# Two heads at once in the halves of TensorE's array, and two chunks in the first recurrence

**Profiler page.** One profiled execution on the slowest core, in us unless ns is written; L12 is line 12 of the kernel. 1 busy time (PEld: TensorE's weight loads), 2 busy tenths in 40 slices (PEclk: granted clock), 3 DMA queues, 4 the chain that ended last, 5 costly groups with the idle time before them and its releaser, 6 DMA issues.

```text
span 4114.1 us, 62688 instructions; the slowest of 8 cores (4103.5 to 4114.1 us)
## 1 busy us (share of the span) xinstructions
PE 3739.6 (91%) x19712; PEld 1656.1 (40%) x19712; DVE 2353.1 (57%) x3584; ACT 1732.4 (42%) x2907; POOL 875.1 (21%) x1642
## 2 busy tenths in 40 slices
PE   6589999899998999989999899989999899999977
PEld 2133434334443344433344344433444344443433
DVE  3564664555655556555666466564666645666443
ACT  2243443435444353543444444344544435443432
POOL 2012122221212212122221222222121221212111
PEclk9679999999999999999999999999999999999988
DMA  9358667795867958679696776979577695867657
GB/s 187 67 72 145 90 106 122 113 171 79 125 126 114 174 78 134 116 117 168 102 159 98 138 124 101 160 111 166 93 115 138 106 170 85 121 108 117 109 91 138
DMA packets 268763, 499.42 MB, mean 121 GB/s; under 512 B 27504, under 2 KB 44144, under 8 KB 267424
## 3 DMA queue, kind: packets, MB, share of 16 engines
q0 software_dynamic: 242320, 444.77, 70.2%
q1 hardware_dynamic: 26128, 50.64, 3.8%
HBM read 889.63 MB, written 33.55 MB: 224 GB/s over the span
## 4 chain that ended last, share of the span: by engine, by line
PE 78%; DVE 10%; issue 5%; ACT 5%; DMA 1%; DVEq 0%; POOL 0%; ACTq 0%; POOLq 0%
PE ps L603 29%; PE ps L620 13%; PE ps L531 5%; PE ps L673 4%; PE ps L468 4%; PE ps L659 3%; PE ps L645 3%; PE ps L440 3%; PE ps L490 3%; PE ps L641 2%; PE ps L646 2%; DMA sb<-ws 1%; PE ps L555 1%; PE ps L643 1%; ACT sb L1153 1%
## 5 line engine op out<-in xcount | busy, mean ns | idle before, releaser
L603 PE MATMUL ps<-sb 128*128 128x512 bf16 x5632 | 1268.1, 383 | 62.2 <-ACT sb L1056 29.1
L338 POOL DMA_DIRECT2D sb<-wm x1088 | 581.4, 539 | 2050.7 <-PE ps L603 898.8
L603 PEld LDWEIGHTS ps<-sb 128*128 128x128 bf16 x5632 | 541.2, 98 | 743.9 <-issue 135.5
L620 PE MATMUL ps<-sb 128*128 128x512 bf16 x2816 | 769.8, 380 | 20.7 <-DVE sb L868 20.7
L881 DVE TENSOR_REDUCE sb<-ps 128x1 f32<-128x640 f32 (+4 forms) x512 | 379.2, 741 | 415.0 <-PE ps L646 413.4
L1139 ACT ACTIVATE sb<-ps,sb 128x512 bf16<-128x512 f32 x352 | 242.4, 689 | 864.9 <-PE ps L603 864.4
L1145 ACT ACTIVATE sb<-ps,sb 128x640 f32<-128x640 f32 (+4 forms) x512 | 373.4, 729 | 551.2 <-DVE sb L881 551.0
L868 DVE SCALAR_TENSOR_TENSOR sb<-ps,sb 128x512 bf16<-128x512 f32 x352 | 262.1, 746 | 553.3 <-ACT sb L1139 552.7
L468 PE MATMUL ps<-sb 128*128 128x512 bf16 x1536 | 341.4, 381 | 45.1 <-DMA sb<-ws 28.9
L1153 ACT COPY sb<-ps 128x640 bf16<-128x640 bf16 (+4 forms) x512 | 316.5, 618 | 32.6 <-PE ps L659 32.5
L890 DVE TENSOR_SCALAR sb<-sb 128x640 bf16<-128x640 f32 (+4 forms) x512 | 264.9, 517 | 88.7 <-DVE sb L886 81.2
(11 more groups left out here) (93 smaller groups left out, 3938.5 us busy)
## 6 DMA issues: line engine op xcount, KB each, us to landing
sb<-wm POOLq DMA_DIRECT2D x960, 256.0 KB, 5.7
sb<-ws POOLq DMA_DIRECT2D x256, 256.0 KB, 5.3
sb<-wa POOLq DMA_DIRECT2D x256, 256.0 KB, 5.0
sb<-wm POOLq DMA_DIRECT2D x128, 192.0 KB, 5.1
sb<-x SPq DMA_DIRECT2D x8, 2048.0 KB, 17.7
x1sp<-sb SPq DMA_DIRECT2D x8, 2048.0 KB, 23.9
sb<-x1sp POOLq DMA_DIRECT2D x8, 2048.0 KB, 17.8
y<-sb SPq DMA_DIRECT2D x32, 512.0 KB, 11.9
```

What stands on the lines that cost most here:

```text
L338: eng.dma_start(out=ring[i % RING][:, 0:n], in_=src[:, 0:n]).then_inc(s_ring[i % RING], 16)
L603: mm = eng.matmul(bank(2 * (j % 2) + o), w[:, t * 128:(t + 1) * 128], hb[:, t, :], start=t == 0, stop=t == 7)
L620: mm = eng.matmul(bank(ht % 2), w[:, jj * 128:(jj + 1) * 128], h3[:, j, :], start=j == 0, stop=j == NJ - 1)
```

**Starting point.**

| | before |
|---|---|
| time, median of three runs | 4117.51 us (lowest 4113.47) |
| the profiled execution | 4115.67 us, span 4114.1 us |
| TensorE busy, matmuls | 3739.6 us, 91% of the span |
| VectorE busy | 2353.1 us, 57% |
| ScalarE busy | 1732.4 us, 42% |
| chain that ended last, by engine | PE 78%, DVE 10%, issue 5%, ACT 5%, DMA 1% |
| granted TensorE clock, mean of the slowest core | 0.967 |

**Reference program.**

```python
# gated recurrence, then layer norm
f = tanh(x @ Wf.T); w = sigmoid(x @ Wi.T); wc = w * silu(x @ Wv.T)
state = f_t * state + wc_t                      # along the sequence
x = layernorm(x + silu(states) @ Wo.T)
# two transformer layers, then layer norm
for l in range(2):
    q, k, v = split(shift_token(x) @ wqkv[l])   # 8 heads of 64
    q, k = rotary_xpos(l2norm(q) * qs, l2norm(k) * ks)
    # windows of 512 keys: a query sees its own window and the one before,
    # masked to i - 512 <= j <= i
    x = x + softmax(q k^T + mask) v @ wo[l]
    h = layernorm(shift_token(x)) * lg + lb
    a, g = split(h @ w1[l] + b1)                # hidden 2730
    x = x + (a * gelu(g)) @ w2[l] + b2
x = layernorm(x)
```

**Modification.** An even and an odd head now form a pair: 16 pairs for 32 units, four query blocks within each pair of heads. The scores of the two heads use rows 0 to 63 and 64 to 127 of the array in turn. VectorE adds the mask in PSUM; the exponential writes bfloat16 and isn't scaled. The transposes are unchanged, but copied to a tile that holds all query blocks of a head. The value products of two heads use the two column halves, up to 512 columns at a time, and a second product of the same form with a tile of ones gives the sums; VectorE takes their reciprocal and scales the output. The down product has one PSUM bank instead of two there. In the first slot the gates of chunks 0 and 1 alternate and share the weights; the second slot has no recurrence.

```diff
+S_LN = {k: PARTS[k + 1][1] for k in range(-1, NS - 1) if PARTS[k + 1][0] == 0}
+S_OF = {k: c for k, c in S_LN.items() if c != 1}
+S_AT = {k: [(q, nt) for nt in range(8) for q in ((0, 1) if c == 0 else (c,))] for k, c in S_OF.items()}
+NSTEP = NP + 2
+W2_IN = ((5, 6), (5, 6), (4, 4), (3, 4), (3, 4)) * 3 + ((5, 6), (5, 6), (0, 22))
...
+        def simm(k, p):
...
+            th, ri = p // 4, p % 4
+            if p:
+                for e in range(2):
+                    eng.wait_ge(s_ex, n_ex[k, p - 1, e])
...
+            for i, (k0, c0, c1) in enumerate(runs):
+                for e in range(2):
+                    p0 = 64 * e
+                    mm = eng.matmul(sims(k, p, e)[:, c0:c1], q_bf[p0:p0 + 64, th, ri * 128:(ri + 1) * 128],
+                                    kbuf[l][p0:p0 + 64, th, k0:k0 + c1 - c0], start=True, stop=True)
...
+        def over_keys(k, th, out, sem_, lhs):
+
+            blocks = (4, 3, 2, 1, 0, 5, 6, 7) if PARTS[k + 1][1] % 4 else (4, 5, 6, 7)
+            for i in blocks:
+                q0, q1 = max(i - 4, 0) * 128, min(i + 1, 4) * 128
+                for e in range(2):
+                    mm = eng.matmul(bank(out, 64 * e, 64 * e + 64, q0, q1), lhs(i, e), pt[th % 2][e][:, i, q0:q1],
+                                    start=i == 4, stop=i == 7)
...
+        def sums(k, th):
+            over_keys(k, th, 1, s_su, lambda i, e: one)
...
# TensorE, the attention of a slot
+                for s in range(NSTEP):
...
+                    for half, n in enumerate(W2_IN[s]):
+                        if half == 0:
+                            if s < NP:
+                                simm(k, s)
+                        elif s % 4 == 1 and s >= 5:
+                            av(k, (s - 5) // 4)
+                        if 1 <= s <= NP:
+                            turn(k, s - 1, half)
+                        if half and s >= 6 and (s % 4 == 2 or s == NSTEP - 1):
+                            sums(k, (s - 5) // 4)
+                        if k in K_M:
+                            for i in range(done, done + n):
+                                w2(k, i)
+                            done += n
...
# VectorE
+        def soft(k, p, e):
...
+            eng.tensor_tensor(ends[0], ends[0], ends[1], OP.add).then_inc(s_mk, 1)
+            eng.wait_ge(s_mk, n_mk[k, p, e])
+            eng.reduce_max(sm[2 * (p % 2) + e][:, 0:1], sims(k, p, e), axis=AX, negate=True).then_inc(s_mx, 1)
...
+        def o_out(k, th, i):
...
+            eng.reciprocal(o_r[:, c0:c1], bank(1, c0=c0, c1=c1)).then_inc(s_rc, 1)
+            eng.wait_ge(s_rc, n_rc[k, th, i])
+            eng.tensor_tensor(o_bf[:, th, c0:c1], bank(7, c0=c0, c1=c1), o_r[:, c0:c1], OP.mult).then_inc(s_ob, 1)
...
# ScalarE
+            eng.activation(att[i][:, 0:width(k, p)], sims(k, p, e), AF.Exp, bias=sm[i][:, 0:1]).then_inc(s_ex, 1)
...
+                    if 1 <= s <= NP:
+                        turned(k, s - 1, 0)
+                        turned(k, s - 1, 1)
+                    if s < NP:
+                        soft(k, s, 0)
+                        soft(k, s, 1)
```

More of the change, by code:

```diff
@@ L27 @@
 WIN = 512
-NU = 32
+NP = 16
 NEG = np.float32(-3.0e38)
@@ L153, in build_program @@
     prm = take(144 * 4)
+    one = take16(64)
     eps = take(32)
@@ L167, in build_program @@
     m_t = tiles(h3raw[:, 0:4096], NT)
+    xs0b, xs1b = (tiles(h3raw[:, i:i + 2048].bitcast(BF16), NT) for i in (0, 2048))
     m_sq = tiles(h3raw[:, 3584:5632].bitcast(BF16), NT)
@@ L172, in build_program @@
     tab = tiles(take16(4 * CK), 4)
-    m_var, m_inv, o_var, o_inv = (take(CK * 4) for _ in range(4))
+    lnraw = take(4 * CK * 4)
+    m_var, m_inv, o_var, o_inv = (lnraw[:, i * CK:(i + 1) * CK] for i in range(4))
     n_std, n_inv = take(CK * 4), take(CK * 4)
@@ L188, in build_program @@
     r_b = [part(20480 + i * 1024, 1024, BF16) for i in range(2)]
-    ex = [part(i * 2560, 2560) for i in range(3)]
-    att = [part(7680 + i * 1280, 1280, BF16) for i in range(3)]
-    pt = [part(11520 + i * 1280, 1280, BF16) for i in range(3)]
+    att = [part(i * 1280, 1280, BF16) for i in range(4)]
+    pt = [[tiles(part(5120 + i * 8192, 8192, BF16), 8) for i in range(2)], [hb, tiles(lnraw.bitcast(BF16), 8)]]
+    o_r = n_std
     def xc(c):
@@ L208, in bcast, with blocks_of, width, sims @@
         return ap.unsqueeze(1).to_broadcast([128, n, CK])
[L210 to L217, removed]
+    def blocks_of(k, p):
+        return range(p % 4 if PARTS[k + 1][1] % 4 else 4, p % 4 + 5)
+    def width(k, p):
+        return 128 * len(blocks_of(k, p))
+    def sims(k, p, e):
+        return psum[:, (2 + 2 * e) * 512:(2 + 2 * e) * 512 + width(k, p)]
+    def WB(k, ht):
+        return 0 if k in K_A else ht % 2
     LNG, LNB, QS, KS, B1A, B1G, B2 = 0, 8, 16, 17, 18, 40, 62
     s_const, s_mask = sem("const"), sem("mask")
-    s_zero, n_zero = sem("zeroed"), 5
+    s_zero, n_zero = sem("zeroed"), 6
     s_ring = [sem(f"ring{i}") for i in range(RING)]
@@ L226, in build_program @@
     s_xin = [sem(f"xin{i}") for i in range(3)]
-    s_xbf, s_tab, s_spl, s_x1a = sem("xbf"), sem("tab"), sem("x1_spilled"), sem("x1_added")
+    s_xbf = [sem(f"xbf{i}") for i in range(2)]
+    s_spl = [sem(f"x1_spilled{i}") for i in range(2)]
+    s_tab, s_x1a = sem("tab"), sem("x1_added")
     s_y = [sem(f"y{i}") for i in range(3)]
-    R8, R4, R2, RJ, RU = range(8), range(4), range(2), range(NJ), range(NU)
-    CS, CF = list(S_OF.values()), list(F_OF.values())
+    R8, R4, R2, RJ = range(8), range(4), range(2), range(NJ)
+    CS = list(S_LN.values())
+    CN = [key for keys in S_AT.values() for key in keys]
+    CG = [(c, nt, g) for c, nt in CN for g in range(3)]
     s_zw, n_zw = sem("wo_sum"), order(K_M, R8)
@@ L245, in build_program @@
     s_hb, n_hb = sem("h"), order(K_M, R8)
[L247 to L254, removed]
+    s_zs, n_zs = sem("gate_sum"), order(CG)
+    s_gt, n_gt = sem("gate"), order(CG)
+    s_t1, n_t1 = sem("v_silu"), order(CN)
+    s_wc, n_wc = sem("wc"), order(CN)
+    s_scan, n_scan = sem("scan"), order(CN)
+    s_car, n_car = sem("carry"), order(CN)
+    s_sg, n_sg = sem("state_sig"), order(CN)
+    s_sbf, n_sbf = sem("state_silu"), order(CN)
     s_zo, n_zo = sem("out_sum"), order(CS, R8)
     s_xo, n_xo = sem("out_added"), order(CS, R8)
-    K_O = sorted(list(S_OF) + list(F_OF))
+    K_O = sorted(list(S_LN) + list(F_OF))
     s_oc, n_oc = sem("o_cast"), order(K_O, R2)
@@ L287, in build_program @@
     s_qk, n_qk = sem("qk"), order(K_A, R8)
[L289 to L297, removed]
+    RP = range(NP)
+    s_sim, n_sim = sem("sim"), order(K_A, RP, R2)
+    s_mk, n_mk = sem("sim_masked"), order(K_A, RP, R2)
+    s_mx, n_mx = sem("sim_max"), order(K_A, RP, R2)
+    s_ex, n_ex = sem("sim_exp"), order(K_A, RP, R2)
+    s_tp, n_tp = sem("attn_turned"), order(K_A, RP, R2)
+    s_pt, n_pt = sem("attn_t"), order(K_A, RP, R2)
+    s_av, n_av = sem("attn_v"), order(K_A, R4)
+    s_su, n_su = sem("attn_sum"), order(K_A, R4)
+    s_rc, n_rc = sem("sum_inv"), order(K_A, R4, R4)
+    s_ob, n_ob = sem("o_bf"), order(K_A, R4, R4)
     s_za, n_za = sem("w1a_sum"), order(K_M, RJ)
@@ L311, in freed @@
         if kind == "sg":
-            return s_zs, n_zs[rest]
+            return s_zs, n_zs[(max(rest[0], 1),) + rest[1:]]
         if kind == "so":
-            return s_zo, n_zo[rest]
+            return s_zo, n_zo[max(rest[0], 1), rest[1]]
         if kind == "qk":
@@ L323, in build_program, with turn_of @@
     key_at = {i: key for key, i in at_ring.items()}
-    SCB = (0, 1, 4, 5)
+    SCB = [(2, 3, 6, 7) if c == 1 else (0, 1, 4, 5) for c in range(NC)]
+    SOB = [(2, 3, 0, 1) if c == 1 else (0, 1, 4, 5) for c in range(NC)]
+    OB = {k: (0, 1) if k == 0 else (6, 7) for k in K_O}
+    S_IN = [xs0b if c == 1 else xs0 for c in range(NC)]
+    S_ST = [xs1b if c == 1 else xs1 for c in range(NC)]
     WOB = (2, 3, 4, 5)
+    def turn_of(c, nt):
+        return (c, (c, nt - 1)) if c < 2 else (nt % 2, (c, nt - 2))
     def VB(k, tt):
@@ L354, in loads_of_w1 @@
                     load(("w1", k, j, o), wm_in[l, 2 * j + o])
+        eng.memset(one, 1.0).then_inc(s_zero, 1)
         eng.memset(eps, 1e-5).then_inc(s_zero, 1)
@@ L430, in wo @@
         def wo(k):
[L431 to L441, removed]
+            eng.wait_ge(s_ex, n_ex[k - 1, NP - 1, 1])
+            eng.wait_ge(s_ob, n_ob[k - 1, 2, 3])
+            for m0 in (0, 4):
+                for i0, i1 in ((0, 3), (3, 4)) if m0 == 0 else ((0, 4),):
+                    for m in range(m0, m0 + 4):
+                        if m % 2 == 0 and i0 == 0:
+                            weights(("wo", k, m // 2))
+                        if m >= 4:
+                            eng.wait_ge(s_xw, n_xw[k, m - 4])
+                        if i1 == 4 and m == 0:
+                            eng.wait_ge(s_ob, n_ob[k - 1, 3, 3])
+                        w = ring[at_ring["wo", k, m // 2] % RING]
+                        for i in range(i0, i1):
```

(232 more changed lines are left out.)

120 lines of the change are left out of this document (48 added, 72 removed).

**Predicted.** TensorE was taken to bound full attention stages before, a loop through ScalarE after. From 4117 us, 40 for attention and 30 for the first two chunks came off: about 4045 us, range 3910 to 4150.

**Outcome.** Faster: a run takes 0.51% less time than it did.

The ratio to the kernel before is 0.9949, with a 95% interval from 0.9932 to 0.9967: on 4116 us that is 21 us less, about 4095 us, where 4045 was forecast. The comparison takes the runs in which both dies kept the same granted clock; the profiled execution took 4097.56 us, span 4096.0 us.

A forecast was written before the change was run, and what follows sets the result against it.

The forecast's parts named there:

- TensorE sets the pace before: Full attention stage before the change: one head and query block takes TensorE 2.55 us; thirty-five steps make about 88 us.
- If the halves overlap, TensorE's work falls by some 20 us a stage: Attention: TensorE's own work per pair of units falls from about 2.9 to 1.7 us, though most won't arrive.
- The rival that the column halves don't overlap: Value and sum products hold up loop and tail by about 8 us more a stage: 4160; slower by over 2%: 0.19.
- The new step is a loop through ScalarE of about 4.5 us, 86 us a stage: Paired attention: next scores wait for copies and exponentials; sixteen pairs 72 us, value products about 4, tail about 10.
- Twelve full stages bring 30 to 45 us: The twelve full attention stages together save 30 to 45 us; the other four stay about even.
- The second slot loses about 60 us, the first grows by about 30: First two chunks: gate products move into the first slot's gaps, weights are read once; 30 us gained.

The follow-up runs named there:

- after: The changed kernel, with paired attention and shared gates in the first slot, against the kernel before: ratio 0.9949, about 4095 us.

**Why the prediction was right in direction and wrong in size.**

**The main cause.** The paired attention took TensorE off the path and put a loop of handovers in its place that is nearly as long. In a step, which is one query block of two heads, come the scores, the transposes, two copies and two exponentials on ScalarE, and only then the next scores. A step takes 4.62 us when nothing disturbs it and 5.11 on average (76.6 us for 15 steps, over twelve full stages and eight cores). TensorE had needed 2.55 us a unit, or 5.1 a pair, and 5.4 a pair on average. What the steps saved, the start and the end of the stage lost. With the paired attention alone, chunk 1's recurrence back in the second slot, the kernel takes 1.0002 times the time of before, although TensorE's matmul busy time falls by 217 us. With 112 us of products added to the changed kernel (525 at 0.213 us), the time rises by 4 us; with the same ScalarE work in the order copy, exponential, copy, exponential, it falls from 0.9949 to 0.9837 of the time before.

**"TensorE sets the pace before": right.** Its units followed one another every 2.55 us with hardly a wait.

**"If the halves overlap, TensorE's work falls by some 20 us a stage": right in kind, and they do overlap.** Matmul busy time fell by 217 us over 16 stages, four of them shorter, which is about 14 us each. The 16 value products of a pair of heads have 5120 columns, which take 2.13 us one after the other (0.213 us for 512); they took 1.21 us (468.23 to 469.44). The Trainium skill, "TensorEngine Tiling (Array Packing)", section "Tiling Modes", says that different tiles load and multiply in parallel; this trace agrees, by the same 1.21 us. The rival that the column halves don't overlap, priced at 4160 us, fell with it.

**"The new step is a loop through ScalarE of about 4.5 us, 86 us a stage": the mechanism was right, the size short.** From the first score on, a full stage of after takes 91.3 us on average: 76.6 for 15 steps, 14.7 for the last step and the tail. The loop was summed as if VectorE were always on time and the clock full. Steps with a down-product addition, a reciprocal (0.95 us for 128 columns) or a value product take 4.7 to 5.8 us. Part of that comes through the down product, which has one bank instead of two: its next products wait until VectorE has added the last sum, and the second transposes wait behind them. Without the mask addition on VectorE this wait fell from 36.8 to 17.9 us, and the kernel took 0.9861 of the time before. What a second bank would be worth wasn't tried. Another part is the clock. In 42 of 96 full stages (twelve on each of eight cores) the second step ran for over 1 us at 1.2 GHz and took 5.81 us instead of 4.62; the tenth step took 7.15 instead of 5.51 in 32 of them, the thirteenth 6.42 instead of 5.58 in 25. That makes an estimated 1.3 us a stage, 15 us in all; the prediction had the clock in the first slot alone. The Trainium skill, "TensorEngine Tiling (Array Packing)", section "Performance Considerations" (PSUM Bottleneck), warns that the copies out of PSUM may become the bottleneck after a fourfold speedup of TensorE, and advises to use both ScalarE and VectorE for them; the runs agree with the warning in that two copies stand in the loop, and no run here tried the advice.

**"Twelve full stages bring 30 to 45 us": the step that failed.** They brought nothing. Two unlike things were set against each other: 88 us of steps before (35 times 2.55 are 89) and 86 us of loop and tail after. What lies between the last up product and the first scores was put at nothing, and the difference of 2 us, 24 in all, was rounded up. Both sums were short by 5 to 6 us: from the first score to the first output product a full stage took 93.9 us and now takes 91.3 (means over the eleven after the second slot). That their difference still came out near 2 us is luck. And it was no gain: the first scores now need PSUM banks that the last up product still holds until VectorE has read them, and start 2.25 us after its start, where they started 0.31 us after it. Before, the first down product waited for the same release, with the first scores already under way. From the last up product to the first output product a full stage took 94.2 us and now takes 93.6, so that 0.6 us are saved instead of 2.5 to 3.8: the steps of a stage save 4.6 us, the last pair and the tail lose 2.0, the start 1.9. The part ahead of the last up product grew by 0.75 us a stage, and the slots came out even; why it grew isn't shown.

The rows of these waits, first of before (L620 the down product, L868 VectorE's end of the up product; the idle time of 20.7 us is last), then from the list of who waited for whom of after (us in total, times, longest; L693 are the scores, L1228 the exponentials, L666 the down product, L940 its addition, L932 the end of the up product):

```profile
L620 PE MATMUL ps<-sb 128*128 128x512 bf16 x2816 | 769.8, 380 | 20.7 <-DVE sb L868 20.7
```

```profile
PE ps L693 <- ACT sb L1228: 232.3, 197, 5.2
...
PE ps L666 <- DVE sb L940: 36.8, 50, 1.8
...
PE ps L693 <- DVE sb L932: 28.3, 15, 2.2
```

28.3 us over 15 stages are 1.9 us a stage ahead of the scores, where the 20.7 us of before stood behind the first of them. The 232.3 us are TensorE's wait for the exponentials.

**"The second slot loses about 60 us, the first grows by about 30": right in sign, both too small.** The second slot lost 72.8 us, since with the recurrence some of its waits went too: ahead of its first score TensorE was idle for 16.4 us and now is for 7.1. The first grew by 54.2, not 30. The gate products of both chunks do fill the gaps: TensorE is busy for 24.89 of 25 us, where before it was busy for 19.01. But they start at 23.5 us instead of 16.6, because the first weights land behind the second chunk's input (with chunk 1 back in the second slot they start at 16.5), and then TensorE waits for VectorE. The stretch and the wait in after (busy by engine with count, clock, DMA share, GB/s; then the timeline of TensorE):

```profile
50.00:75.00 25.00, 24.89 (x115) 11.33 (x116) 15.68 (x24) 8.35 (x16) 3.17 (x6) 1.00 1.05 212
```

```profile
23.54 85.59 PE L511 MATMUL ps<-sb 128*128 128x512 bf16 x377 [23.54 <-DMA sb<-ws]
...
139.50 1.03 PE L561 MATMUL ps<-sb 128*128 128x512 bf16 x4
155.45 1.44 PE L536 MATMUL ps<-sb 128*128 128x512 bf16 x3 [14.93 <-DVE sb L864]
```

The second half of chunk 1's output waits 14.93 us for additions that stand, in VectorE's order, behind the whole normalization of chunk 0. The attention of this slot is 8 us longer as well; 2 of them come with the paired attention alone, and the rest is put down to chunk 1's normalization on VectorE, which is argued and not shown. It runs at a granted clock of 0.50 in both kernels (175 to 225 us before, 225 to 275 us after). 72.8 less 54.2 are 18.6 us: with the paired attention at nothing, this is most of the measured gain of 21, whose interval is 14 to 28. What each of these waits in the first slot is worth by itself wasn't tried.

**What to carry to other kernels.**

Work taken from the engine that sets the pace is worth only the distance to the next loop: before counting it, write down the handovers of one step, each engine's order included, and compare that sum with the present step. A stage is compared from edge to edge, with the waits for the banks that the new layout takes over. Where an engine comes to wait often, look at its clock too. When two engines hand work to and fro, alternate it in the order in which the inputs become ready; here that order alone was worth 46 us, twice what the change itself brought.

**What the runs showed of the hardware that was not expected.**

With TensorE waiting before each set of scores, its granted clock falls for moments to 1.2 GHz in the middle of a stage; before the change, the same stage stayed at 1.00 throughout. Two stretches of a full stage of after (busy us with count of TensorE, its weight loads, VectorE, ScalarE and GpSimd, granted clock, DMA share, GB/s):

```profile
1155.00:1167.00 12.00, 8.72 (x55) 3.92 (x55) 10.15 (x18) 5.90 (x9) 1.06 (x2) 0.79 0.33 54
1167.00:1179.00 12.00, 10.33 (x81) 4.71 (x80) 7.06 (x13) 5.85 (x9) 1.59 (x3) 0.93 0.29 42
```

With 112 us of products added in the waits, the mean granted clock rose from 0.958 to 0.966, near the 0.967 of before. In all 96 full stages the second and the tenth step then took their full-clock lengths, 4.62 and 5.44 us, and what the clock gave back there paid for much of what was added.
